# Placing the first entry's x and routing ahead of the weight rows, with eight chunk buffers and a bias spread by TensorE

## The edit

The sync engine issues A, B, the output scales, the bias as one row of 8 KB and the whole first x before any W block; the stacked output scales are written before the fifth W block, and the second x is loaded by row blocks, each as a W slot's last sign is taken. TensorE transposes the first x and makes its products before the W loop. Even chunks are copied by ACT and odd ones by DVE, each through a PSUM bank of its own, into eight chunk buffers. The softmax ops of the first entry run on DVE between the first three copies of W; the transposes of its results stand behind those of the fourth W block. The bias row is multiplied with a column of ones on TensorE in four pieces, and DVE copies each to SBUF. The rounding of the second adapter's scaled A goes from ACT and DVE to POOL. The preparation of gate and scales is reordered. The diff, cut to its core:

```diff
--- before.py
+++ after.py
@@ -295,32 +297,31 @@
             sp.dma_start(icss[:], ics_v).then_inc(ics_in, 16)
             sp.dma_start(acol[:].rearrange("p a c r -> p a (c r)"), a_v).then_inc(a_in, 16)
             sp.dma_start(gate[:], gate_v).then_inc(gate_in, 16)
+            sp.dma_start(brows[:], lora_b.rearrange("a r i -> (a r) i")).then_inc(b_in, 16)
+            sp.dma_start(ofull, ocs.rearrange("e (j n) -> (e j) n", n=P)).then_inc(ocs_in, 16)
+            sp.dma_start(biasb[0:1, :], bias.rearrange("(a o) -> a o", a=1)).then_inc(bias_in, 16)
+            sp.wait_ge(order_ok, 3)
+            first = entry(x_v, 0)
+            for q in range(Q):
+                load_x(first, 0, q)
             for w in range(WT):
-                if w == 1:
-                    sp.dma_start(brows[:], lora_b.rearrange("a r i -> (a r) i")).then_inc(b_in, 16)
-                if w == 3:
-                    sp.wait_ge(order_ok, 3)
-                    first = entry(x_v, 0)
-                if w in X_LOAD:
-                    load_x(first, 0, X_LOAD[w])
                 if w == 4:
-                    sp.dma_start(ofull, ocs.rearrange("e (j n) -> (e j) n", n=P)).then_inc(ocs_in, 16)
+                    sp.wait_ge(opart_ok, 3)
+                    for i in range(PARTS):
+                        for jj in range(PARTS):
+                            row = (i * PARTS + jj) * E
+                            sp.dma_start(oparts[row:row + E, :].rearrange("e (j n) -> e j n", n=P),
+                                         op16[jj]).then_inc(ostack_in, 16)
                 if w >= 4:
                     sp.wait_ge(sign_ok, w - 3)
                 sp.dma_start(xb[:, 1, w % 4, :], w_v[w]).then_inc(w_in[w % 4], 16)
-            sp.dma_start(biasb[:], bias.rearrange("(a o) -> a o", a=1).broadcast_to([P, O])).then_inc(bias_in, 16)
-            sp.wait_ge(opart_ok, 3)
-            for i in range(PARTS):
-                for jj in range(PARTS):
-                    row = (i * PARTS + jj) * E
-                    sp.dma_start(oparts[row:row + E, :].rearrange("e (j n) -> e j n", n=P),
-                                 op16[jj]).then_inc(ostack_in, 16)
-            sp.wait_ge(sign_ok, WT)
             second = entry(x_v, 1)
-            for q in range(Q):
-                load_x(second, 1, q)
+            for t in range(T):
+                sp.wait_ge(sign_ok, WT - T + t + 1)
+                sp.dma_start(xb[:, 1, t, :], second[:, t, :]).then_inc(x_in[1][t], 16)
             def last_block(k, here, q):
...
-                        take_weights(a01[0], 0)
-                        take_weights(a01[1], 1)
+            def g_rounds(par, grp):
+                n = Q * par + grp
+                sl = slice(grp * CQ, (grp + 1) * CQ)
+                pool.wait_ge(gfull_ok, n + 1)
+                nc.gpsimd.tensor_copy(g[:, par, 0, sl, :], gtmp[:, grp % 2]).then_inc(ghigh_ok, 1)
+                pool.wait_ge(ghigh_ok, n + 1)
+                nc.gpsimd.tensor_tensor(g[:, par, 1, sl, :], gtmp[:, grp % 2], g[:, par, 0, sl, :],
+                                        ALU.subtract).then_inc(glow_ok, 1)
+            scale_for(a01[0], 1, None)
+            for grp in range(Q):
+                if grp >= 2:
+                    pool.wait_ge(glow_ok, grp - 1)
+                g_full(a01[0], grp)
+            scale_for(a01[1], 2, Q)
+            pool.wait_ge(glow_ok, Q)
+            for grp in range(Q):
+                if grp >= 2:
+                    pool.wait_ge(glow_ok, Q + grp - 1)
+                g_full(a01[1], grp)
+                g_rounds(1, grp)
@@ -528,17 +552,50 @@
                 nc.scalar.activation(rT[:, par], psR[0:K2], ACT.Copy).then_inc(rT_ok, 1)
-            for w in range(WT):
+            act.wait_ge(ident_ok, 4)
+            nc.scalar.activation(mx[0:1, 0:1], ident[0:1, 0:1], ACT.Sign).then_inc(warm_ok, 1)
+            for n in (2, 3):
+                act.wait_ge(gtiles_done, 1)
+                act.wait_ge(btr_done, n + 1)
+                nc.scalar.activation(bc[:, n * CQ:(n + 1) * CQ, :, :],
+                                     psB[n].rearrange("p (c a r) -> p c a r", c=CQ, a=NA), ACT.Copy).then_inc(bt_act_ok, 1)
+            def evac_x0(u):
+                act.wait_ge(xtr_done, u + 1)
+                if u >= XTB:
+                    act.wait_ge(bx_done, u // CQ - 1)
+                nc.scalar.activation(xT[:, u % XTB], psT[:, 0, :].rearrange("p (t n) -> p t n", t=T), ACT.Copy).then_inc(xT_ok, 2)
+            def high(grp):
+                act.wait_ge(gfull_ok, grp + 1)
+                g_high(0, grp)
+            def sign(w):
                 act.wait_ge(w_in[w % 4], 16 * (w // 4 + 1))
                 if w >= 2:
                     act.wait_ge(wtr_done, w - 1)
                 nc.scalar.activation(sgn[:, w % 2, :], xb[:, 1, w % 4, :], ACT.Sign, saturate=False).then_inc(sign_ok, 1)
-                for u in EVAC.get(w, []):
-                    evac_x(u, u + 1, u // CQ if u >= XTB else None)
-                if w in SPLIT:
-                    n = SPLIT[w]
-                    act.wait_ge(gfull_ok, n + 1)
-                    g_high(n // Q, n % Q)
+            for u in range(0, C, 2):
+                evac_x0(u)
+                if u == 8:
+                    high(0)
+                if u == 12:
+                    high(1)
+            sign(0)
+            evac_acc(Q)
+            sign(1)
+            exps(1)
+            high(2)
+            sign(2)
+            high(3)
+            for w in range(3, WT):
+                sign(w)
+                if w == 4:
+                    act.wait_ge(ostack_in, 16 * K2 // E)
+                    evac_pr(0, 1)
                 if w >= 8 and w % 4 == 0:
                     if w == 8:
                         act.wait_ge(btr_done, Q)
@@ -546,20 +603,12 @@
                     q = w // 4 - 2
                     act.wait_ge(m_done, q + 1)
                     evac_m(0, q, psM2[q % 2]).then_inc(m_ok, 1)
-            evac_x(C - 1, C, Q - 1)
-            evac_acc(Q)
-            act.wait_ge(m_done, Q - 1)
-            evac_m(0, Q - 2, psM2[(Q - 2) % 2]).then_inc(m_ok, 1)
-            exps(1)
-            evac_x(C, C + 1, Q)
-            evac_x(C + 1, C + 2, Q)
-            act.wait_ge(m_done, Q)
-            evac_m(0, Q - 1, psM2[(Q - 1) % 2]).then_inc(m_ok, 1)
+            for q in (Q - 2, Q - 1):
+                act.wait_ge(m_done, q + 1)
+                evac_m(0, q, psM2[q % 2]).then_inc(m_ok, 1)
             nc.scalar.activation(scaled[0:1, 0, 0:1], ident[0:1, 0:1], ACT.Copy).then_inc(oscale_ok, 1)
-            act.wait_ge(ostack_in, 16 * K2 // E)
-            evac_pr(0, 1, psR0)
-            for u in (C + 2, C + 3):
+            for u in range(C, C + CQ):
                 evac_x(u, u + 1, Q)
@@ -663,60 +712,71 @@
                 sl = slice(grp * CQ, (grp + 1) * CQ)
                 V.tensor_tensor(g[:, par, 1, sl, :], gtmp[:, grp % 2], g[:, par, 0, sl, :], ALU.subtract).then_inc(glow_ok, 1)
+            def evac_bt(n):
+                dve.wait_ge(btr_done, n + 1)
+                V.tensor_copy(bc[:, n * CQ:(n + 1) * CQ, :, :],
+                              psB[n].rearrange("p (c a r) -> p c a r", c=CQ, a=NA)).then_inc(bt_ok, 1)
+            def evac_x0(u):
+                dve.wait_ge(xtr_done, u + 1)
+                if u >= XTB:
+                    dve.wait_ge(bx_done, u // CQ - 1)
+                V.tensor_copy(xT[:, u % XTB], psT[:, 1, :].rearrange("p (t n) -> p t n", t=T)).then_inc(xT_dve_ok, 1)
+            def evac_bias(q):
+                dve.wait_ge(brow_done, q + 1)
+                V.tensor_copy(biasb[:, q * QW:(q + 1) * QW], psM2[q % 2]).then_inc(biasb_ok, 1)
...
+            evac_x0(3)
+            evac_x0(5)
+            split_oscale()
+            for u in range(7, C, 2):
+                evac_x0(u)
+                if u == 11:
+                    g_low(0, 0, 1)
             g_low(0, 1, 2)
@@ -770,16 +830,23 @@
                     after(9)
                     parts(2, rd).then_inc(rp_ok, 1)
+            fixed = lambda per, c: c
+            between = {"shift": 0, "routing": 1, "part 2": 2}
+            for op in SOFTMAX_OPS:
+                softmax(fixed, op)
+                if op == "shift":
+                    evac_bias(0)
+                    evac_bias(1)
+                if op == "routing":
+                    evac_bias(2)
+                    evac_bias(3)
+                if op in between:
+                    evac_w(between[op])
+                if op == "routing":
+                    g_low(0, 2, 3)
+            g_low(0, 3, 4)
             for w in range(3, WT):
                 evac_w(w)
-                if w == 6:
-                    split_oscale()
-                if w in SPLIT:
-                    n = SPLIT[w]
-                    g_low(n // Q, n % Q, n + 1)
-            fixed = lambda per, c: c
-            for op in SOFTMAX_OPS:
-                softmax(fixed, op)
@@ -868,20 +935,23 @@
```

(181 more changed lines are left out.)

4 lines of the change are left out of this document (removed).

## What the kernel has to compute

```python
Bx  = einsum('bni,bri->bnr', x, B[ids])            # rank 16
c   = einsum('bnr,bor->bno', Bx, A[ids])           # the conditioned input
routing   = softmax(c @ gate_w.T)                  # 8 experts
in_scale  = routing @ in_channel_scale
out_scale = routing @ out_channel_scale
out = x + (c * in_scale) @ sign(weight).T * out_scale + bias
```

## The kernel as it stood

| what | value |
|---|---|
| median of three runs | 411.36 us (411.32 to 411.4) |
| the profiled execution | 411.48 us, span 409.7 us, mean granted clock 0.989 |
| busy, share of span: PE (TensorE) | 375.7 us, 92% |
| PEld (its weight loads) | 198.7 us, 49% |
| DVE | 215.1 us, 53% |
| ACT | 210.6 us, 51% |
| POOL (GpSimd) | 244.4 us, 60% |
| chain that ended last | PE 71%, DMA 9%, POOL 7%, ACT 6%, issue 3% |

### Profiler output for the unedited kernel

One profiled execution on the slowest core, in us unless ns is written; L12 is line 12 of the kernel. 1 busy time (PEld: TensorE's weight loads), 2 busy tenths in 40 slices (PEclk: granted clock), 3 DMA queues, 4 the chain that ended last, 5 costly groups with the idle time before them and its releaser, 6 DMA issues.

```text
span 409.7 us, 6138 instructions
## 1 busy us (share of the span) xinstructions
PE 375.7 (92%) x1982; PEld 198.7 (49%) x1982; DVE 215.1 (53%) x412; ACT 210.6 (51%) x354; POOL 244.4 (60%) x237
## 2 busy tenths in 40 slices
PE   0759989999999999999999999999999999998894
PEld 0645645655554545454545454555554555554331
DVE  5652332256953345365943245465933245366995
ACT  1567976465844334465834344456734344465552
POOL 3351205999789433199899241399899151499022
PEclk9979999999999999999999999999999999999998
DMA  7999995907765353267566253276566445262366
GB/s 238 416 410 411 411 421 158 354 2 258 256 207 207 102 206 107 99 239 276 206 207 218 102 193 142 100 252 225 209 206 208 161 146 187 103 226 103 136 241 239
DMA packets 40957, 87.98 MB, mean 215 GB/s; under 512 B 4698, under 2 KB 5850, under 8 KB 38618
## 3 DMA queue, kind: packets, MB, share of 16 engines
q1 hardware_dynamic: 40922, 87.53, 58.5%
HBM read 53.67 MB, written 33.55 MB: 213 GB/s over the span
## 4 chain that ended last, share of the span: by engine, by line
PE 71%; DMA 9%; POOL 7%; ACT 6%; issue 3%; SPq 1%; DVE 1%; ACTq 1%; POOLq 0%; DVEq 0%
PE ps_m L849 22%; PE ps_pre L998 20%; PE ps_x_T L826 11%; DMA x_rows<-in_L_ffn_weight_dram 9%; PE ps_p_T L835 7%; POOL x_rows L436 6%; PE ps_oscale L996 6%; PE ps_pre L849 2%; ACT scaled L535 2%; ACT scaled L592 2%; PE ps_p_T L843 1%; ACT m_rows L512 1%; PE ps_p_T L858 1%; ACT x_T L509 1%; SPq L311 0%
## 5 line engine op out<-in xcount | busy, mean ns | idle before, releaser
L436 POOL TENSOR_TENSOR x_rows<-x_rows,bias_rows 128x512 f32<-128x512 f32 x128 | 158.0, 1273 | 14.0 <-DMA bias_rows<-in_L_ffn_bias_dram 14.0
L803 DVE TENSOR_TENSOR ps_pre<-ps_pre,scaled 128x512 f32<-128x512 f32 x124 | 86.3, 696 | 141.8 <-ACT scaled L592 113.2
L509 ACT ACTIVATE x_T<-ps_x_T 128x512 f32<-128x512 f32 x128 | 73.9, 597 | 112.4 <-PE ps_x_T L826 98.9
L998 PE MATMUL ps_pre<-m_rows,p_T 128*128 128x512 f32 x256 | 131.3, 593 | 0.3 <-DVE x_rows L794 0.3
L849 PE MATMUL ps_m<-sign_w_T,g_parts 128*128 128x512 fp8e4 x448 | 104.6, 381 | 0.0
L592 ACT ACTIVATE scaled<-ps_oscale 128x512 f32<-128x512 f32 x128 | 76.3, 596 | 25.3 <-PE ps_oscale L996 25.1
L826 PEld LDWEIGHTS ps_x_T<-ident,x_rows 128*128 128x128 f32 x512 | 61.3, 142 | 55.6 <-issue 47.6
L794 DVE TENSOR_TENSOR x_rows<-ps_pre,x_rows 128x512 f32<-128x512 f32 x124 | 85.6, 690 | 3.3
L462 POOL TENSOR_TENSOR g_parts<-g_full,g_parts 128x512 f16<-128x512 f32 x24 | 27.9, 1161 | 88.3 <-ACT g_parts L503 88.3
L826 PE MATMUL ps_x_T<-ident,x_rows 128*128 128x128 f32 x512 | 76.0, 277 | 0.0
L849 PEld LDWEIGHTS ps_m<-sign_w_T,g_parts 128*128 128x128 f16 x448 | 43.7, 98 | 55.6 <-issue 13.3
(11 more groups left out here) (109 smaller groups left out, 166.1 us busy)
## 6 DMA issues: line engine op xcount, KB each, us to landing
x_rows<-in_x_dram SPq DMA_DIRECT2D x32, 1024.0 KB, 5.1
out_dram<-x_rows SPq DMA_DIRECT2D x31, 1024.0 KB, 4.3
x_rows<-in_L_ffn_weight_dram SPq DMA_DIRECT2D x16, 1024.0 KB, 11.0
a_cols<-in_L_cond_A_dram SPq DMA_DIRECT2D x1, 1024.0 KB, 6.1
m_rows<-in_L_cond_B_dram SPq DMA_DIRECT2D x1, 1024.0 KB, 9.0
bias_rows<-in_L_ffn_bias_dram SPq DMA_DIRECT2D x1, 1024.0 KB, 10.5
out_dram<-x_rows SPq DMA_DIRECT2D x4, 256.0 KB, 3.2
out_scale_stack<-p_T SPq DMA_DIRECT2D x9, 32.0 KB
```

The lines of the kernel that those rows point to most:

```text
L436: nc.gpsimd.tensor_tensor(xs, xs, biasb[:, q * QW:(q + 1) * QW], ALU.add).then_inc(xbias_ok, 1)
L509: nc.scalar.activation(xT[:, u % XTB], psT[:, u % 2, :].rearrange("p (t n) -> p t n", t=T), ACT.Copy).then_inc(xT_ok, 1)
L803: V.tensor_tensor(to, pre, by, ALU.mult).then_inc(mul_done, 1)
L998: mm(psPre[:, bank(k, s)], pT[:, k.par, t, :], m[:, sl], start=True, stop=True).then_inc(pre_done, 1)
```

## Timing with the edit

The kernel now needs 1.4% more time.

The changed kernel took 416.83 us (median; 416.61 to 418.22) beside 411.34 us before in the same comparison: ratio 1.014, 95% interval 1.0118 to 1.0162. It is slower by 5.5 us, where 1.4 us less was forecast.

What follows compares the result with a forecast made beforehand. TensorE was taken to limit the head once the softmax ended: 43 + 27.7 + 6.9 = 77.6 us, plus about 2, first tile at 79.6, 1.4 us earlier. Kernel predicted at 410.0 us, likeliest 405.8 to 414.6.

Steps and rivals of the forecast that it cites:

- mostly inside the wait for the softmax: Head, TensorE: spreading the bias adds four matmuls of about 0.86 us, most of them hidden while TensorE waits for the softmax.
- the softmax end at 41 us: Head, VectorE: first entry's softmax is a chain with bias and W copies of about 0.7 us each between its steps.
- the start of the products: Head, TensorE: it stops for the softmax behind the fourth W block, so products with W start near 43 us.
- the products and transposes: Head, TensorE: sixteen products of 1.73 us and eleven or twelve transposes of about 0.6 us follow, 27.7 + 6.9 us.
- the last copy of M and the next entry's chunks: End of the head: these add about 2 us, putting the first output tile at 79.6 us.
- The strongest way to the other side: Head: softmax chain ends 3 us later than reckoned, every later W product waits behind it; kernel about 413 us.
- The loop is untouched: Loop over entries: keeps its work, so only the start of the first output tile, 80.96 us before, counts.
- The x work did run ahead of W: Head, TensorE: 12.6 us of x chunks and products leave the backlog and run before W, ending near 30 us.
- W would not limit the end: End of the head: W itself should not limit, as a slot comes free about four blocks ahead of its use.

## Looking back

### Why the prediction was wrong

**What made the kernel slower.** The bias spread by TensorE, put into the first entry's softmax. With the bias put back as a 1 MB transfer the kernel took 413.4 us instead of 416.8; with the nine small writes of the stacked output scales left out as well it took 410.9, no different from the kernel before (411.3 to 411.6), which does make these writes. Leaving out the writes alone gave nothing (417.5). The two costs stand one behind the other: the bias sets when products with W can begin, and only when it is gone do the small writes ahead of the fifth W block set when they begin.

**The step that failed.** The forecast priced four bias matmuls at 0.86 us each, "mostly inside the wait for the softmax", had the softmax end at 41 us and the products start near 43. They took 1.1, 1.7, 2.0 and 2.0 us: the clock fell to 1.2 GHz at 33.6 us, near the end of the first of them, and stayed there until 50.6 (at the full clock, in other runs, one took 0.9 to 1.1 us). And the wait they were to hide in was made by them. VectorE's softmax steps stood in its program between copies of the bias and of W: 12.6 us from the first step to the last, of which the bias accounts for 7.7 (4.9 us once it was gone), 2.8 us in the four copies and 4.7 in waits for the four matmuls. The softmax ended at 45.4 us and the products began at 47.8.

**Where the 8.2 us between forecast and trace went.** First output tile at 87.8 us instead of 79.6: 4.8 us in the start of the products (47.8 instead of 43.0), 2.4 us in the products and transposes (37.0 instead of 34.6: the first product at half clock took 3.20 us instead of 1.73, and TensorE stood idle for 1.8 us, 1.4 of them around the last W block, while the transposes took 0.5 us each instead of 0.6), and 1.0 us in the last copy of M and the next entry's chunks (3.0 instead of 2).

**The strongest way to the other side was right in kind and too small.** It said that a softmax chain 3 us late would give about 413 us. The chain was 4.4 us late, and the half clock and the tail added the rest.

**What was right.** The loop is untouched: 328.6 to 328.7 us from the first tile to the end in both kernels. The x work did run ahead of W (products of x ended at about 31 us, forecast 30), and the sixteen products of 1.73 us were the bulk of what lay behind the late start.

**W would not limit the end.** This was nearly right for the changed kernel as it stands: its last sign came at 74.2 us instead of 65.6 and TensorE waited 0.6 us for it, yet earlier blocks alone bought nothing (417.5 us without the stack writes, 417.7 with them spread out). It is wrong as soon as the bias is out of the way: then TensorE waited 2.2 us for the fifth block, and taking the writes away was worth another 2.5 us (413.4 to 410.9). The forecast had not looked at the nine writes at all. Before the change they were issued behind the last W block, where from 62 us on the transfers had room; after it they stood ahead of the fifth block, which was issued at 33.0 us (35.8 with the bias as a transfer) though its slot was free at 31. And with both costs taken away the last sign started at 65.8 us, no earlier than before the change, after a wait of 1.1 us for its block: the whole first x now goes over ahead of W, and the transfers, at 417 GB/s from 20 to 72 us, were as full as before (413 from 20 to 62). From the last sign to the first tile it took 14.0 us instead of 15.4, so that the x work moved ahead saved 1.25 us at the first tile in that trace. That W is what limits the gain there is read from these rows; no run tested it.

**What stays open.** How much of the 3.4 us that the bias cost is the half clock and how much the order on VectorE. Five extra matmuls held the clock some 4 us longer and cut the softmax from 12.6 to 9.8 us in the profiled execution, but the median stayed at 416.75 us, as the filling itself ran ahead of the softmax's transposes. A full clock would not have come from leaving the bias out: with the bias as a transfer the clock still stood at 1.2 GHz from about 36.5 to 46.8 us. A kernel with the bias as a transfer and the writes behind the last W block, as before the change, was not run, so it is not shown that the 410.9 us can be had with the output scales in place. Nor was it looked into why executions of the kernel without bias matmuls and writes spread over 2.9 us, and those of before over 0.7; its median is no different from before.

### What to carry to other kernels

Work that "fits into a wait" must be off the chain that makes the wait: here four small matmuls and their copies were queued between the steps of the softmax that everything waited for. Price matmuls in a head like this one by rows taken at the low clock (here 2.0 us, not 0.86); the trace before the change had such rows, for instance its first product with W, 2.82 us, most of it at a granted clock of 0.50, where the next one took 1.89. Before moving work ahead of a load, look at what the transfers will do meanwhile: here they were full, and W came no sooner. And when two costs lie in series, take them away one at a time and together: leaving out the writes gave nothing by itself, and 2.5 us once the bias was out of the way.

### What the runs showed of the hardware

- **The clock stayed low while TensorE was recorded busy.** In the changed kernel the granted clock was 0.50 from about 33.6 to 50.6 us, while the engine, with bias matmuls of a single row and transposes of W, was recorded busy 2.00 of every 2 us from 34 to 42. It rose only behind the softmax's transposes and most of the first product with W. The Trainium skill says in "TensorE: Matmul & The Clock Gate", Part 1, that "the default state is throttled, and activity releases the throttle"; the recorded busy time of this trace was no sign of such a release. Whether the single-row matmuls kept the clock low was not isolated; they are not needed for it to fall, as with the bias as a transfer it fell at about 36.5 us, behind 2 us in which TensorE was busy for 0.30.
- **Small writes within SBUF cost time between large loads.** Each stack write is 32 KB in pieces of 256 B, from SBUF to eight rows of SBUF. Between W blocks one of them stretched the spacing from 2.5 to 3.1 us, and with the writes spread over the blocks 379 GB/s were moved from 44 to 66 us instead of 422. The Trainium skill says in "DMA: Bandwidth & Descriptors", "Why small descriptors are slow (HBM only)", that transfers within SBUF don't suffer the penalty of small ones. This trace doesn't bear that out for such writes: 0.6 us for 32 KB, where 1 MB of W takes 2.5 us. Whether the piece size, the few rows or the queue is the reason was not separated. The 80 GB/s that the changed kernel moved from 32 to 34 us are no measure of it: without the writes it was 172 GB/s in the same window, as no new W block had a free slot before 31 us.
